# Two-row AdaLN block with attention: the projection of the unit four ahead moved to the end of each iteration

### What does this kernel compute?

```python
def _L1_attn_ref(x, wq, wk, wv, wo):
    q = einsum('btd,od->bto', x, wq)          # k, v alike; split into 16 heads of 64
    q = apply_rotary_emb(q, cos, sin)         # k alike
    scores = einsum('bhid,bhjd->bhij', q, k) * HEAD_DIM ** -0.5
    scores = where(causal, scores, -inf)
    probs = softmax(scores, axis=-1)
    out = einsum('bhij,bhjd->bhid', probs, v)
    return einsum('btd,od->bto', out, wo)
...
h = _layernorm(x) * (1 + ca) + sa
x = x + ga * _L1_attn_ref(h, wq, wk, wv, wo)
```

### What was edited?

The projection of unit u + 4 goes from behind `turn(u)` to the end of iteration u, behind `fill_slot(u)`, and `project_out(u - 1)` now comes ahead of `fill_slot(u)`. On VectorE the shuffle and the cosine product of a unit move by one iteration, from iteration u - 4 to iteration u - 3.

```diff
@@ VectorE
                 if u == PAIRS + 1:
                     apply_gate(ATTEND, 0, bank[OUT_BANK][:, 0:T])
-                if u + AHEAD < UNITS:
-                    rotate_swap(u + AHEAD)
-                    rotate_cos(u + AHEAD)
+                if 1 <= u and u - 1 + AHEAD < UNITS:
+                    rotate_swap(u - 1 + AHEAD)
+                    rotate_cos(u - 1 + AHEAD)
                 if u + 2 < UNITS:
                     row_max(2 * u + 4)
@@ TensorE
             for u in range(UNITS - 2):
                 turn(u)
-                if u + AHEAD < UNITS:
-                    project(u + AHEAD)
                 if u + 2 < UNITS:
                     scores(u + 2)
                 weigh(u)
-                fill_slot(u)
                 if u >= 1:
                     project_out(u - 1)
+                fill_slot(u)
+                if u + AHEAD < UNITS:
+                    project(u + AHEAD)
                 if u == UNITS - 4:
                     to_d_major(GELU, 0, halves(bank[0]))
```

### What did one profiled run look like?

One profiled execution on the slowest core, in us unless ns is written; L12 is line 12 of the kernel. 1 busy time (PEld: TensorE's weight loads), 2 busy tenths in 40 slices (PEclk: granted clock), 3 DMA queues, 4 the chain that ended last, 5 costly groups with the idle time before them and its releaser, 6 DMA issues.

```text
span 129.1 us, 2623 instructions; the slowest of 8 cores (126.6 to 129.1 us)
## 1 busy us (share of the span) xinstructions
PE 115.4 (89%) x817; PEld 87.6 (68%) x817; DVE 89.3 (69%) x348; ACT 73.1 (57%) x222; POOL 69.2 (54%) x76
## 2 busy tenths in 40 slices
PE   5969999799957996959999999999999997969991
PEld 2629746567447595647779877897788765848891
DVE  6667618681958979998788887789877983815311
ACT  3150586541041466287797667866796676954350
POOL 2280735947333874999679758598549750000200
PEclk9999599959999999999999999999999999999999
DMA  3799993000000000000000000000000000000011
GB/s 87 163 247 302 284 309 119 3 0 0 0 0 0 0 8 0 0 3 0 3 0 5 0 0 0 5 0 3 8 0 0 0 0 0 5 0 0 0 43 46
DMA packets 3572, 5.29 MB, mean 41 GB/s; under 512 B 979, under 2 KB 2517, under 8 KB 3558
## 3 DMA queue, kind: packets, MB, share of 16 engines
q1 hardware_dynamic: 2948, 4.99, 13.5%
q10 hardware_dynamic: 578, 0.07, 0.4%
q0 software_dynamic: 32, 0.07, 0.2%
HBM read 4.86 MB, written 0.26 MB: 40 GB/s over the span
## 4 chain that ended last, share of the span: by engine, by line
PE 62%; DVE 15%; issue 8%; ACT 6%; DMA 4%; POOL 3%; ACTq 0%; DVEq 0%; POOLq 0%
PE bank L1113 10%; PE bank L1081 8%; PE bank L1093 7%; PE bank L1140 6%; DMA woutT<-in_woutT_dram 4%; PE bank L1049 3%; PE bank L1029 3%; PE bank L856 3%; PE bank L857 2%; PE bank L858 2%; PE bank L1098 2%; ACT turned L788 2%; POOL w_lo L616 2%; PE bank L1042 2%; PE bank L877 2%
## 5 line engine op out<-in xcount | busy, mean ns | idle before, releaser
L647 POOL TENSOR_TENSOR rope_b<-rope_s,rope_tab 128x512 f32<-128x512 f32 x16 | 20.4, 1277 | 17.0 <-DVE rope_s L475 15.9
L656 POOL TENSOR_TENSOR qk<-rope_a,rope_b 128x512 f32<-128x512 f32 x15 | 19.2, 1278 | 1.3 <-DVE rope_a L478 0.2
L788 ACT ACTIVATE turned<-bank 128x512 f32<-128x512 f32 x32 | 17.4, 596 | 2.9 <-PE bank L1098 2.6
L601 POOL TENSOR_TENSOR rstd<-var_eps,minus_half 128x2 f32<-128x2 f32 x8 | 5.7, 706 | 23.6 <-DVE var_eps L331 23.6
L1113 PE MATMUL bank<-turned,val 128*64 128x256 f32 (+1 forms) x128 | 13.9, 337 | 1.7 <-ACT turned L788 1.6
L797 ACT ACTIVATE probs<-bank,nmax 128x256 f32<-128x256 f32 x32 | 15.4, 481 | 0.0
L1081 PE MATMUL bank<-qk 64*128 64x128 f32 (+1 forms) x128 | 14.8, 349 | 0.5 <-ACT probs L797 0.5
L496 DVE CUSTOM_DVE_ANT_0 bank<-bank,causal 128x256 f32<-128x256 f32 x32 | 14.9, 466 | 0.0
L1113 PEld LDWEIGHTS bank<-turned,val 128*64 128x64 f32 x128 | 8.2, 136 | 8.9 <-issue 6.9
L795 ACT ACTIVATE probs<-bank,nmax 128x128 f32<-128x128 f32 x32 | 11.8, 369 | 3.1 <-DVE nmax L496 3.1
L1093 PE MATMUL bank<-ident,probs 128*128 128x128 f32 x96 | 13.2, 273 | 0.0
(11 more groups left out here) (129 smaller groups left out, 267.2 us busy)
## 6 DMA issues: line engine op xcount, KB each, us to landing
w_attn<-in_w_attn_dram SPq DMA_DIRECT2D x3, 512.0 KB, 8.8
wmod<-in_wmod_dram SPq DMA_DIRECT2D x4, 192.0 KB, 4.5
w<-in_w_dram SPq DMA_DIRECT2D x2, 256.0 KB, 6.7
rope_tab<-in_rope_dram SPq DMA_DIRECT2D x1, 512.0 KB, 6.9
woT<-in_woT_dram SPq DMA_DIRECT2D x1, 512.0 KB, 8.7
x<-in_x_dram SPq DMA_DIRECT2D x2, 128.0 KB, 3.4
out_dram<-x SPq DMA_DIRECT2D x2, 128.0 KB, 1.7
m<-in_m_dram SPq DMA_DIRECT2D x1, 128.0 KB, 4.0
```

The source lines that it names most:

```text
L647: pool.tensor_tensor(rope_b[:, u % 2, :], rope_s[:, u % 2, :], rope_tab[:, 2:4, :].rearrange("p a t -> p (a t)"), ALU.mult)\
L656: pool.tensor_tensor(qk[:, u % QK_DEPTH, :], rope_a[:, u % 2, :], rope_b[:, u % 2, :], ALU.add)\
L788: act.activation(turned[:, h % 4, :], turn_bank(u, side)[:, :], ACT.Copy).then_inc(turned_out, 1)
```

### What were the times without the change?

| | before |
|---|---|
| median of 3 runs (range) | 131.86 us (131.64 to 133.28) |
| profiled execution: time / span of the slowest core | 130.9 us / 129.1 us |
| spans of the 8 cores | 126.6 to 129.1 us |
| busy PE | 115.4 us (89%) |
| busy DVE | 89.3 us (69%) |
| busy ACT | 73.1 us (57%) |
| busy POOL | 69.2 us (54%) |
| chain of waits, by engine | PE 62%, DVE 15%, issue 8%, ACT 6%, DMA 4%, POOL 3% |
| product of `project`, first of three (L856) | x32, 320 ns mean, idle before it 3.0 us, 1.8 of them ended by `rope_a` |
| product of `weigh` (L1113) | x128, 337 ns mean, idle before it 1.7 us, 1.6 of them ended by `turned` |

### What did the forecast say?

The prediction took the loop from iteration 2 on to last as long as TensorE's work plus any hole in it. Terms of 2.5 + 0.8 + 0.8 = 4.1 us took 131.9 to 136.0 us, range 133.2 to 138.5.

### Did it help?

New time over old: 1.068, so slower.

The changed kernel takes 140.9 us (median of four runs, 140.28 to 141.05) against 131.75 us for the kernel before beside it (131.22 to 133.28). The ratio is 1.068, with a 95% interval of 1.065 to 1.072: about 9 us slower. The profiled execution took 141.05 us, with a span of 139.3 us on its slowest core (135.3 to 139.3 over the eight). The forecast was 136.0 us with a range up to 138.5.

What follows compares the result with a forecast made beforehand.

Steps and rivals of the forecast that it cites:

- A hole of 0.25 us in each of ten iterations: Loop, iterations 2 to 11: only the scores cover ScalarE's copy, so the weigh starts 1.11 us after them, not 0.86; 2.5 us.
- The projection of unit 5 falls out of the slack at the start: Start: this projection, done today while ScalarE waits for GpSimd's shift, falls behind the first full weigh; about 0.8 us more.
- At the start the earlier scores bring nothing: Start: earlier scores and a shorter VectorE chain gain nothing, because ScalarE waits 3.16 us for GpSimd's unmoved shift.
- At the end 0.8 us: VectorE's iteration 12: unit 15's rotation moves ahead of the normalisation for which TensorE already waits 0.63 us; estimated 0.8 us more.
- The rival: Loop keeps pace as ScalarE starts turned copies earlier; start saves about 1 us; about 131.5 us; chance of within 2%: 0.24.

### Why was the prediction wrong?

The forecast was 136.0 us, at most 138.5; the kernel took 140.9. The direction held, and so did the mechanism of the largest term. The main cause of the 9 us, with 3.9 of them, is the one that was forecast: without the projection only the scores cover ScalarE's copy of the turned probabilities, TensorE waits 0.30 us ahead of each weigh, and the interval between two units grows from 4.23 to 4.62 us. With other work of 0.44 us, the output projection, put between the turn and the scores, the interval came back to 4.24 us and the kernel from 137.04 to 134.24 us, on a base in which two other losses had been taken out. Three steps failed: the size of this hole, the chain at the end of the loop, and a loss to TensorE's clock that was put at nothing.

- *A hole of 0.25 us in each of ten iterations, so 2.5 us.* Mis-sized. The weigh starts 0.36 us later behind the scores (1.22 for 0.86), and the undisturbed intervals are 0.39 us longer. From the scores of unit 4 to those of unit 14 the loop takes 46.29 us for 41.73. Of these 4.56 us, 0.7 is the projection of unit 15, next point, and 3.9 the holes. The 0.25 was read from iteration 12 of the kernel before, which has no projection. But there the copies began at 103.53 and the scores at 103.65, 0.12 us later; in the changed loop both begin together. Those 0.12 us hid a third of the hole.
- *The projection of unit 5 falls out of the slack at the start, 0.8 us.* Right, with 0.7 us by count: one projection more, six products at 0.12 us apart, lies between the scores of unit 3 and those of unit 14, and shows in the interval from unit 13 to 14, which grew by 0.98 us with its hole. No run tests this term by itself.
- *At the start the earlier scores bring nothing, as ScalarE waits for GpSimd's shift.* True of the time at which the scores of unit 3 start (56.1 us before and 56.2 us after, as medians over the cores), and the missed loss lies right there. The two waits of 1.24 and 0.49 us, with the projection of unit 5 between them, became one of 2.43 us, and behind it TensorE's granted clock fell to 0.50 on the slowest core: the stretch from unit 3 to 4 took 7.02 us there for 4.35. Six of eight cores lost 1.4 to 2.8 us so, one before the change. With ten filler products in the wait the stretch took 4.36 to 4.37 us on all eight cores and the kernel 138.65 us, 2.25 less. The Trainium skill, "TensorE: Matmul & The Clock Gate", section "Part 1: The HAM clock gate", says that half clock is the default state and activity releases it; the trace agrees: the granted clock of the slowest core is 0.50 from 60 to 64 us, behind the wait, and from 68 to 105 us, with the loop running, it is 1.00 on every core. The two cores that kept their clock here lost it behind the wait at the end of the loop, with four others: the stretch from unit 14 to the end took 28.6 to 29.4 us on these six, for 27.6 us on the slowest core, whose clock held. Both places together, the clock cost each core 1.6 to 2.9 us (what its two stretches took over 4.36 and 27.6 us). Why it fell on some cores and not on others behind the same wait, no run here shows.
- *At the end 0.8 us, since the rotation of unit 15 comes ahead of the normalisation on VectorE.* The place was right, the chain and the size were not: the interval from unit 14 to 15 grew by 2.1 us. The rotation in VectorE's queue is the small part. It comes late for GpSimd, whose queue has its work on unit 15 ahead of the `rstd` that the normalisation needs, so TensorE's wait went from 0.63 to 2.63 us. With the `rstd` put in front of GpSimd's unit 15 the wait was 1.01 us: 1.6 of the 2.0 us are GpSimd's order. In the 0.4 that were left the normalisation started 0.13 us later behind the scores, and its two products took 0.98 us for 0.60, beside GpSimd's work. The prediction followed the moved instruction on its own engine and not the next queue.
- *The rival: ScalarE starts its copies earlier and the loop keeps its pace.* It does not: in the changed kernel ScalarE stands idle for 0.29 us ahead of the copies, waiting for TensorE's transposes.

Put together: 3.9 for the holes, 0.7 for the projection, 2.1 at the end and, as the median over the cores, 2.6 for the clock make 9.3 us, for the measured 9.15; the forecast had 2.5, 0.8, 0.8 and nothing. The clock's part differs from core to core, and the time is that of the slowest, so the terms do not add exactly. With filler and `rstd` both in place the kernel took 137.04 us, so these two together were worth 3.9 us, where alone they gave 2.25 and 1.05: either one alone left the clock to fall at the other place.

### What carries over to other kernels?

Work that looks movable on a full engine may be what covers another engine's answer; before moving it, take the time from the request to the answer and count what else stands between them. When a neighbouring iteration serves as the model of the new order, compare the starts in it too, not only the wait. And follow a postponed result through every queue that it passes: what stands behind it there is postponed with it, and several short waits that merge into one long one can cost clock on top of time.

### What did the runs show of the hardware?

Behind a wait of 2.43 us TensorE's clock fell to half in six of eight cores; the cost came after the wait, as 1.4 to 2.8 us of slower products. With the same stretch in three waits of 1.1, 1.2 and 0.5 us, in the kernel before, it fell in one of eight, and with filler in the wait in none. At the end of the loop a wait of 2.6 us did the same in six of eight cores. In the run with the output projection between scores and weigh a wait of 3.01 us did it on the slowest core: the scores behind it took 1.65 us.

Four products of 128 rows took 0.44 us from their first start to the next group's among other products of that kind, but 0.65 us between the scores (64 rows) and the weigh (64 columns): where a piece is put can cost half of it again.

Two normalisation products of VectorE took 0.60 us while GpSimd stood idle, and 0.98 us while it added up unit 15, on each of the eight cores (0.97 to 0.99).
